# Reordering the first layer's slot on five engine queues: output copies early on ScalarE, places of their own for logarithms, norms, gates and lengths

**Trace summary.** One profiled execution on the slowest core, in us unless ns is written; L12 is line 12 of the kernel. 1 busy time (PEld: TensorE's weight loads), 2 busy tenths in 40 slices (PEclk: granted clock), 3 DMA queues, 4 the chain that ended last, 5 costly groups with the idle time before them and its releaser, 6 DMA issues.

```text
span 1388.0 us, 32703 instructions
## 1 busy us (share of the span) xinstructions
PE 1197.3 (86%) x12540; PEld 878.3 (63%) x12540; DVE 932.0 (67%) x1785; ACT 812.4 (59%) x1487; POOL 618.7 (45%) x1192
## 2 busy tenths in 40 slices
PE   5777999889989998998988989988688988799991
PEld 1123676667766766776766767677565545599891
DVE  5748567778868885887986776777465857434232
ACT  5867766667877665887676666575333433333330
POOL 0016555456665473664765567575501000404314
PEclk9979678889989996999998999999788998899996
DMA  4022411112112212121211222231010110469892
GB/s 140 1 64 72 128 48 46 43 43 68 48 43 47 53 34 65 42 54 52 57 45 35 70 67 55 58 67 33 11 28 13 21 31 3 182 199 332 273 337 53
DMA packets 130106, 106.18 MB, mean 77 GB/s; under 512 B 59472, under 2 KB 116816, under 8 KB 129696
## 3 DMA queue, kind: packets, MB, share of 16 engines
q1 hardware_dynamic: 127904, 99.90, 25.6%
q0 software_dynamic: 2048, 4.20, 0.9%
HBM read 84.21 MB, written 15.73 MB: 72 GB/s over the span
## 4 chain that ended last, share of the span: by engine, by line
PE 43%; DVE 19%; issue 15%; POOL 10%; ACT 8%; DMA 3%; SPq 2%; POOLq 0%; DVEq 0%; ACTq 0%
PE pair L719 6%; DVE vc L1462 5%; PE bank L1015 5%; POOL SU L1878 4%; POOL SU L1874 3%; PE bank L969 3%; PE bank L1022 3%; DVE X L1594 3%; PE pair L683 2%; PE bank L771 2%; PE bank L757 2%; PE bank L764 2%; PE pair L651 2%; DVE PP L1545 1%; ACT L1166 1%
## 5 line engine op out<-in xcount | busy, mean ns | idle before, releaser
L1874 POOL TENSOR_TENSOR SU<-SU 128x28 f32<-128x28 f32 (+6 forms) x448 | 188.1, 420 | 35.3
L1878 POOL TENSOR_TENSOR SU<-SU 128x28 f32<-128x28 f32 (+6 forms) x448 | 187.9, 419 | 35.1
L1462 DVE SCALAR_TENSOR_TENSOR vc<-vy,conv,vc 128x512 f32<-128x512 f32 x192 | 147.2, 767 | 7.3 <-ACT vc L1159 2.6
L1853 POOL TENSOR_TENSOR st<-st,nh 128x4 f32<-128x4 f32 x16 | 19.8, 1235 | 252.2 <-DVE st L1438 214.7
L719 PE MATMUL pair<-SM,KQ 64*128 64x128 f32 (+1 forms) x512 | 85.9, 415 | 52.8 <-ACT V L1250 41.8
L1462 DVE SCALAR_TENSOR_TENSOR kc<-ky,conv,kc 128x512 f32<-128x512 f32 x162 | 124.1, 777 | 8.4 <-ACT kc L1133 5.1
L1775 DVE TENSOR_TENSOR vy<-bank,vc 128x512 f32<-128x512 f32 x46 | 31.8, 692 | 98.8 <-PE bank L1015 97.6
L719 PEld LDWEIGHTS pair<-SM,KQ 64*128 64x128 f32 x512 | 45.6, 214 | 79.3 <-issue 49.9
L651 PE MATMUL pair<-xnT,WQ 128*128 128x512 f32 x128 | 79.2, 705 | 5.9 <-ACT qb L1133 5.1
L746 PE MATMUL bank<-XP,AM 64*64 64x32 f32 x2048 | 72.6, 222 | 11.2 <-DVE XP L1565 9.1
L757 PE MATMUL bank<-YP,PP 64*64 64x32 f32 x2048 | 75.0, 225 | 5.5 <-DVE PP L1556 5.5
(11 more groups left out here) (306 smaller groups left out, 3166.3 us busy)
## 6 DMA issues: line engine op xcount, KB each, us to landing
AM<-in_wex_dram SPq DMA_DIRECT2D x32, 768.0 KB, 6.2
SM<-dscr SPq DMA_DIRECT2D x58, 256.0 KB, 3.7
V<-in_wex_dram SPq DMA_DIRECT2D x14, 768.0 KB, 6.3
et<-dscr SPq DMA_DIRECT2D x38, 256.0 KB, 3.8
SM<-fscr SPq DMA_DIRECT2D x64, 128.0 KB, 3.0
scratch<-AM SPq DMA_DIRECT2D x128, 48.0 KB, 1.8
SU<-scratch SPq DMA_DIRECT2D x128, 32.0 KB
xs<-idle SPq DMA_DIRECT2D x2, 1472.0 KB, 9.6
```

What stands on the lines that cost most here:

```text
L1462: e.scalar_tensor_tensor(c, y[:, :, k:k + 256], conv[:, ct, k:k + 1], c, ALU.mult, ALU.add).then_inc(s_c, 1)
L1874: e.tensor_tensor(tmp[:, :, 0:k, 0:15 - k], sub[:, :, 0:k, k:k + 1].to_broadcast([128, 2, k, 15 - k]), sub[:, :, k:k + 1, k + 1:16].to_bro ...
L1878: e.tensor_tensor(sub[:, :, 0:k, k + 1:16], sub[:, :, 0:k, k + 1:16], tmp[:, :, 0:k, 0:15 - k], ALU.subtract).then_inc(s_su, 1)
```

**Starting point.**

- median of 3 runs: 1397.53 us (1395.29 to 1403.85)
- the profiled execution: 1389.83 us, span 1388.0 us
- TensorE matmul busy: 1197.3 us (86% of the span)
- VectorE busy: 932.0 us (67%)
- ScalarE busy: 812.4 us (59%)
- GpSimd busy: 618.7 us (45%)
- granted TensorE clock, mean: 0.905 of full

**Task.**

```python
q = _causal_conv_silu(x @ Wq.T, conv_q); k = ...; v = ...   # width-4 causal convolution, then Silu
q, k = _l2_norm(q), _l2_norm(k)
alpha = exp(-exp(A_log) * softplus(x @ Wa.T + dt_bias))     # decay gate per head and token
beta = 2 * sigmoid(x @ Wb.T)
# per token: S = alpha * (S - beta * k k^T S) + k v^T;  o = S^T q
o = _rms_norm(o)
x = x + o.reshape(Bx, Tx, H * DV) @ Wo.T
x = x + _layernorm(x) @ sign(weight).T                      # second block; then attention, then a mixture of experts
```

**Modification.** Only the order of items in the loop's queues changes, and one item is dropped: ScalarE's `exp_ahead`, an activation of one element that loads the Exp table at the end of a slot. On ScalarE the output copies `ot` of the previous unit move to the head of the next slot, between the exponentials, and the value copies `vV` follow them; `lengths1` and `gates2` (logarithms) move ahead of the key copies. On VectorE, the norm's statistics and `lengths2` move to the head of the slot, `inv_p` behind the first masked products, the convolution taps between the masked products, `rms` behind `inv_y`, and the second output accumulation `wout(w, 1)` behind the value convolution. On TensorE `squares`, `kproj`, `wout` and `vtr` change places. On GpSimd the power of the output norm comes ahead of `scaled`.

```diff
--- before.py
+++ after.py
@@ -1064,12 +1064,12 @@
                 if gap(s, "gates") is not None: gates(s // NG)
                 if gap(s, "norm") is not None: norm(gap(s, "norm"), bank[2], None, s)
                 if gap(s, "signed") is not None: signed_mm(gap(s, "signed"), bank[2], None, s)
-                if has_w: squares(w)
                 more(s, 2)
+                if 0 < g < NN: vtr(2 * g - 1)
                 if has_g: gram(g, 1)
-                if 0 < g < NN: vtr(2 * g - 1)
                 if has_j: inv_b(j, 1)
                 elif j < 0: fill(4)
+                if has_w: squares(w)
                 more(s, 3)
                 if has_g: gram(g, 2)
                 if has_j: inv_c(j)
@@ -1078,7 +1078,6 @@
                 if has_g: vproj(2 * g)
                 if has_j: inv_d(j)
                 elif j < 0: fill(2)
-                if has_p: kproj(2 * s + 2)
                 if has_w: wout(w, 0)
                 elif w < 0: fill(2)
                 if has_g: vproj(2 * g + 1)
@@ -1087,8 +1086,8 @@
                 more(s, 5)
                 if has_k: ksel(2 * s)
                 if has_k: ksel(2 * s + 1)
-                if has_w: wout(w, 1)
-                elif w < 0: fill(2)
+                if has_p: kproj(2 * s + 2)
+                if has_w and not has_g: wout(w, 1)
                 for it in PREP0.get(s, []): prep(*it)
                 if has_j: solve2(j)
                 elif j < 0: fill(2)
@@ -1099,12 +1098,14 @@
                 if has_j: solve3(j)
                 elif j < 0: fill(2)
                 more(s, 7)
+                if has_w and has_g: wout(w, 1)
+                elif w < 0: fill(2)
                 if has_i: inv_b(i, 0)
                 if has_j: out(j, 0)
                 elif j < 0: fill(2)
                 more(s, 8)
+                if has_j: out(j, 1)
                 if has_g: vtr(2 * g)
-                if has_j: out(j, 1)
                 more(s, 9)
 
             for t in range(DRAIN, NTICK):
@@ -1362,47 +1363,47 @@
                 has_l, p = s % NG == 0 and LAG < s <= NN, s // NG - 1
                 has_e = s % NG == NG - 1 and LAG < s < NN
                 if has_g: exp(g, 0)
-                if 0 <= j - 1 < NN - 3: ot(j - 1, 0)
+                if 0 <= w < NN - 3: ot(w, 1)
+                if 0 < g <= NN: vV(2 * g - 2)
                 if g == NN: vV(2 * g - 1)
                 if has_g: exp(g, 1)
-                if has_g: exp(g, 2)
                 if has_l: lengths2(p)
                 if s % NG == 3 and 1 <= s // NG < NP: gates1(s // NG)
+                if 0 <= w < NN - 3: ot(w, 0)
                 more(s, 0)
                 more(s, 1)
+                if 0 < g < NN: vV(2 * g - 1)
+                if has_g: exp(g, 2)
                 if gap(s, "norm") is not None: norm(gap(s, "norm"))
                 more(s, 2)
-                if 0 < g < NN: vV(2 * g - 1)
                 more(s, 3)
                 if has_k: ksilu(2 * s)
-                if has_k: ksq(2 * s)
                 if s == 37: item("QQ", 0)
                 if s == 38: item("KK", 0)
                 if has_j: inv_n(j)
                 if has_j: inv_yf(j)
                 more(s, 4)
+                if has_k: ksilu(2 * s + 1)
                 if has_j: inv_o(j)
-                if has_k: ksilu(2 * s + 1)
+                if has_k: ksq(2 * s)
                 if has_k: ksq(2 * s + 1)
                 if has_g: vcopy(2 * g)
+                if has_j: u1(j)
                 if has_g: vcopy(2 * g + 1)
-                if has_j: u1(j)
                 more(s, 5)
                 if has_p: kcopy(2 * s + 2)
+                if has_e: lengths1(s // NG)
+                if s % NG == 3 and 1 <= s // NG < NP: gates2(s // NG)
                 for it in PREP0.get(s, []): item(*it)
                 more(s, 6)
-                if has_p: kcopy(2 * s + 3)
+                if has_g: vsilu(2 * g)
                 if has_j: u2(j)
                 more(s, 7)
+                if has_p: kcopy(2 * s + 3)
                 if has_j and j >= NN - 3: ot(j, 0)
-                if has_g: vsilu(2 * g)
                 if has_g: vsilu(2 * g + 1)
-                if has_e: lengths1(s // NG)
-                if s % NG == 3 and 1 <= s // NG < NP: gates2(s // NG)
-                if 0 <= g < NN - 1: exp_ahead()
-                if has_g: vV(2 * g)
                 more(s, 8)
-                if has_j: ot(j, 1)
+                if has_j and j >= NN - 3: ot(j, 1)
                 more(s, 9)
 
             for t in range(DRAIN, NTICK):
@@ -1794,44 +1795,45 @@
                 has_l, p = s % NG == 0 and LAG < s <= NN, s // NG - 1
                 has_e = s % NG == NG - 1 and LAG < s < NN
                 has_n = s % NG == NG - 1 and s + 1 < NN
+                if has_l: lengths2(p)
+                if gap(s + 1, "norm") is not None: norm(gap(s + 1, "norm"))
                 if has_k: kconv(2 * s)
                 for it in PREP0.get(s - 1, []):
                     if it[0] != "V": item(*it)
-                if has_l: lengths2(p)
                 if has_k: kconv(2 * s + 1, [0])
-                if has_j: inv_p(j, 1)
                 if has_g: am(g, 0)
                 if has_g: am(g, 1)
+                if has_j: inv_p(j, 1)
                 more(s, 0)
                 more(s, 1)
-                if has_w: rms(w)
-                more(s, 2)
+                if has_k: kconv(2 * s + 1, [1])
                 if has_g: am(g, 2)
                 if has_g: am(g, 3)
                 if has_j: inv_y(j, 1)
+                more(s, 2)
+                if has_w: rms(w)
+                for k in {4: [0], 5: [1, 2], 6: [3], 7: [4]}.get(s % NG, []):
+                    if LAG < s < NN: gates2(s // NG, k)
+                more(s, 3)
+                if has_g: am(g, 4)
+                if has_g: am(g, 5)
+                if has_k: kconv(2 * s + 1, [2])
                 if gap(s, "gates") is not None: gates1(s // NG)
                 if gap(s, "lengths") is not None: lengths(gap(s, "lengths"))
                 if gap(s, "signed") is not None: signed(gap(s, "signed"), bank[2])
-                more(s, 3)
-                if has_g: am(g, 4)
-                if has_g: am(g, 5)
-                if has_k: kconv(2 * s + 1, [1, 2])
                 more(s, 4)
                 if has_i: inv_0(i)
                 if has_w: wout(w, 0)
+                if has_e: lengths1(s // NG)
                 more(s, 5)
                 if has_g: vconv(2 * g)
-                if has_j and has_g: solve2(j)
-                if has_w: wout(w, 1)
-                if has_j and not has_g: solve2(j)
+                if has_w and not has_g: wout(w, 1)
+                if has_j: solve2(j)
                 more(s, 6)
                 if has_i: inv_p(i, 0)
-                if has_e: lengths1(s // NG)
                 more(s, 7)
-                for k in {4: [0], 5: [1, 2], 6: [3], 7: [4]}.get(s % NG, []):
-                    if LAG < s < NN: gates2(s // NG, k)
-                if gap(s + 1, "norm") is not None: norm(gap(s + 1, "norm"))
                 if has_g: vconv(2 * g + 1)
+                if has_w and has_g: wout(w, 1)
                 if has_i: inv_y(i, 0)
                 more(s, 8)
                 if gap(s + 1, "norm") is not None: norm2(gap(s + 1, "norm"))
@@ -1932,12 +1934,12 @@
             causal(0)
             for s in range(LAG, NN + LAG + 3):
                 g, w = s - LAG, s - LAG - 3
-                if g + 1 < NN: scaled(g + 1)
                 if w >= 0:
                     e.wait_ge(s_r1, w + 1)
                     if w:
                         e.wait_ge(s_x, 8 * w)
                     e.tensor_tensor(RR[:, 1, :, :], RR[:, 0, :, :], nh[:, :].rearrange("p (t h) -> p t h", t=4), ALU.pow).then_inc(s_r2, 1)
+                if g + 1 < NN: scaled(g + 1)
                 if s == 34:
                     e.wait_ge(s_gd, 7 * NP)
                     e.wait_ge(s_gk, 3 * 24)
```

**Effect.** Faster: a run takes 7.4% less time than it did.

The changed kernel takes 1290.9 us (median of 9 runs, 1287.0 to 1298.7) against 1396.7 us (10 runs): ratio 0.926, 95% interval 0.922 to 0.930. The ratio is taken from fast runs alone, those within 1.5% of the fastest of their kernel, and so is not quite that of the two medians (0.924). The gain by the medians is 106 us, well over twice what was forecast. The profiled executions differ by 1388.0 - 1292.4 = 95.6 us of span.

The account below looks back on a forecast made before the run. TensorE was taken to bound the slot loop, made to wait by two in-order queues. About 20, about 15 and perhaps 1 us for each of six slots summed to about 40 us, 35 kept: 1362 us, range 1325 to 1398.

Parts of the forecast that it names:

- danger on the slower side: Head of VectorE's slot: statistics, length work and later rms delay the gram's masking, granted clock drops; then about 1420 us.
- Six slots with logarithms give perhaps 1 us each: Slot loop, six slots with logarithms: perhaps 1 us gained each, with another Silu load where ScalarE otherwise idles.
- ScalarE's new head is no shorter than its old tail: ScalarE, slot start: table load, exponentials and copy take no less than the old tail; 0.6 to 0.9 us counted per slot.
- About 20 us from moving the second output accumulation behind the second value convolution: Ordinary slots: last Silu and output copy come about 1.1 us earlier; 0.6 to 0.9 us for each of 30 slots.
- About 15 us from the norm's statistics at the head of the slot: Norm slots: GpSimd's substitution starts earlier, without the long variance wait; 2 to 3 us for each of 7 slots.
- A little more: VectorE: convolution taps fill its waits for the gram products; a small further gain, given no number.

**Why the prediction was right in direction and far too small.**

It forecast 1362 us, a gain of 35 us; the gain was 106 us. The main cause of the measured outcome: in the slot loop TensorE no longer waits for ScalarE's output copy at the start of each slot (36.2 us before, 1.2 us after, between 200 and 900 us), and since it no longer stands still there its granted clock stays up. Of the loop's 93 us, 38 us are waiting that went and 55 us the same matmuls in less busy time; time at 1.2 GHz went from 164 to 36 us. The clock's part was shown apart: with idle matmuls put into the waits of the old kernel and nothing moved, all four runs (1350.4 to 1352.7 us) were faster than any of seven without them (1363.8 to 1407.3 us, median 1399.7), and the time at 1.2 GHz in the loop fell from 164 to 63 us.

The steps, one by one:

- **The clock had no term in the sum.** The prediction named it only as a danger on the slower side, though the kernel before had a granted clock of 0.905 and slots at 0.70 to 0.76. A wait was priced at its length. This is the step that failed: the 38 us of waiting that went are close to the 35 us forecast, in part by luck, since the terms below were not all right; the 55 us that the sum put at nothing are the rest of the loop's gain.
- **"Six slots with logarithms give perhaps 1 us each."** With ScalarE's logarithms alone put back at the slot's end the kernel took 1318.8 us, 28 us more, or nearly 5 us each (16 us in the loop of its traced run). The waits that came back were 11.3 us; the time at the lower clock rose by 25 us. Between the two kernels these six slots gained 33 us.
- **ScalarE's new head is no shorter than its old tail, so the early place of the copies has no term.** The durations are as counted, but the old order also had a value copy in front of the output copy, and against the new TensorE order it waits 1.50 us for transposes. With the copies alone put back the kernel took 1314.3 us, 23 us more, with a gram wait of up to 1.0 us in 27 slots. Adding up durations on one queue missed what that queue waits for.
- **About 20 us from moving the second output accumulation behind the second value convolution.** Near: with it put back the kernel took 1309.1 us, 18 us more (10 us in the loop of its traced run), and TensorE's wait for the output copy came back, 15.3 us in 27 times.
- **About 15 us from the norm's statistics at the head of the slot.** Right in size and place: with them and the gate steps put back the kernel took 1301.6 us, 11 us more, with the seven slots that hold a norm 0.8 to 3.2 us longer, 14 us in all, while GpSimd waited up to 10.1 us for the variance.
- **"A little more" from the interleaved head**, the new order of the first items of a slot. Far off: with the old order there on VectorE and TensorE alone the kernel took 1324.1 us, 33 us more. The reason given, that VectorE's waits are filled, is not what showed: in their old place TensorE's products of the squares wait for a copy that the new ScalarE order makes later (17.8 us in 19 times).

The five undoings add up to 28 + 23 + 18 + 11 + 33 = 113 us, beside 106 us gained; in the loops of the traced runs they are 76 us beside 93. No single item is the cause. Two of the five (the copies and the head) were undone against queues that had been changed to fit them, so their prices are those of a misfit between queues and not of that order in the old kernel, which was not tried. Nor was the order of the key copies and squares on ScalarE, of the projections on TensorE or of the power on GpSimd put back by itself. The feared slowdown, statistics and rms delaying the masked products with the clock dropping behind it, showed in part: TensorE's wait for these products grew from 5.6 to 16.0 us, in pieces of up to 1.2 us, but the time at the lower clock shrank all the same.

**What to carry to other kernels.**

When the granted clock is below full in a stretch, price a wait of TensorE by the slot that it stands in and the time at the lower level that follows, not by its own length; filling the waits with idle matmuls is a cheap test of that price. In a pipeline of in-order queues look for what stands between the last long dependency and the copy that releases the next product, and move the rare items (logarithms with their table loads, statistics) to where that engine waits anyway. Move the items of the partner engines with it: an order that is good on one queue costs time against the other's old order.

**What the hardware showed.**

A short wait could be enough for the clock to fall. In the old kernel TensorE waited 1.49 us ahead of a gram; the gram's second four products then took 1.09 us, and the slot's granted clock was 0.76; with six idle matmuls in that wait they took 0.63 us, and the slot stayed at 1.00.

The level did not follow waits alone. In the changed kernel, in one slot with a lengths logarithm, TensorE had no wait over 0.5 us ahead of the fall: it did 16 products of 16 columns for the lengths (2 x 1.06 us), then a transpose at the full clock, and the next gram products took 1.22 us, against 0.70 us. The slot's 29.57 us had only 0.5 us without a matmul, at a granted clock of 0.88. With the old order at the head of the slot on VectorE and TensorE the same 16 products stood in three such slots, and the clock stayed at 1.00; why is open. On the other side plain slots with 2 us of waiting, in pieces of under 1.0 us, stayed at 1.00 (24.2 us in the kernel before, 23.9 us after).

The Trainium skill says of this, in "TensorE: Matmul & The Clock Gate", Part 1, that "the default state is throttled, and activity releases the throttle"; the run with idle matmuls agrees, with 63 us at the lower level instead of 164 us.

A table load took 1.28 us, and the next activation started 1.29 to 1.30 us after the load's start (521.71 to 523.01 us before the change, 462.16 to 463.45 us after it), with no further idle time. The Trainium skill, "ScalarE: Activation LUTs", What ACT_TABLE_LOAD costs, gives 1283 ns for the load and a drain of about 1380 ns, 2.66 us together; the first agrees with this trace, the drain does not show here, so that one load more in a slot cost ScalarE 1.3 us.
